# Second attention weighted in two passes, and the last expert layer's loads, routing, gathers and sums put in another order

**Profile.** The page is one execution under the profiler, slowest core; times in us unless marked ns, Lnnn a source line. Parts: engine busy times, 40 slices in busy tenths (PEclk is TensorE's granted clock), DMA queues, the critical chain, the costliest instruction groups (busy, mean ns, idle before and its releaser), DMA issues. The chain is left out here.

```text
span 1616.5 us, 29673 instructions
## 1 busy us (share of the span) xinstructions
PE 1373.0 (85%) x9235; PEld 1214.9 (75%) x9267; DVE 1088.5 (67%) x2906; ACT 893.3 (55%) x2258; POOL 570.9 (35%) x801
## 2 busy tenths in 40 slices
PE   3899999999999999996799995688998996318991
PEld 2799989898999999895599995567777775117881
DVE  6676767676776767676455555589999896385443
ACT  5455555565655556555344445577777774335550
POOL 4121323223232322231356650354444441006771
PEclk8899999999999999998799997889999998558996
DMA  3000000000000000000100000765434403602335
GB/s 128 13 8 1 21 1 19 0 19 0 19 0 19 0 0 19 0 1 1 53 14 27 13 0 27 219 78 69 52 52 52 52 0 92 175 3 85 101 104 176
DMA packets 62926, 69.38 MB, mean 43 GB/s; under 512 B 5601, under 2 KB 58001, under 8 KB 62865
## 3 DMA queue, kind: packets, MB, share of 16 engines
q1 hardware_dynamic: 57488, 53.93, 15.2%
q0 software_dynamic: 5376, 14.69, 2.9%
HBM read 51.82 MB, written 16.78 MB: 42 GB/s over the span
## 5 line engine op out<-in xcount | busy, mean ns | idle before, releaser
L454 POOL TENSOR_TENSOR l0a_probs<-l0a_probs,a_inverse 128x128 f32<-128x128 f32 x64 | 25.7, 402 | 512.1 <-DVE a_inverse L761 512.1
L663 ACT ACTIVATE l0a_probs<-a_score,a_shift 128x128 f32<-128x128 f32 (+3 forms) x256 | 134.2, 527 | 70.0 <-DVE a_shift L756 64.0
L1403 ACT ACTIVATE a_probs<-a_score,a_shift 128x128 f32<-128x128 f32 (+3 forms) x256 | 134.5, 528 | 53.6 <-DVE a_shift L1472 53.6
L751 DVE CUSTOM_DVE_ANT_0 a_score<-a_score,l0c_causal_row 128x128 f32<-128x128 f32 (+3 forms) x256 | 123.4, 503 | 4.2 <-PE a_score L51 1.7
L1483 DVE TENSOR_TENSOR a_pT_lo<-a_turn,a_pT_hi 128x384 fp32r<-128x384 f32 (+1 forms) x192 | 111.9, 594 | 18.0 <-ACT a_pT_hi L1414 17.0
L769 DVE TENSOR_TENSOR a_pT_lo<-a_turn,a_pT_hi 128x384 fp32r<-128x384 f32 (+1 forms) x192 | 114.9, 599 | 13.4 <-ACT a_pT_hi L673 11.8
L1468 DVE TENSOR_REDUCE a_peak<-a_score 128x1 f32<-128x128 f32 (+3 forms) x256 | 118.8, 485 | 4.3 <-PE a_score L1317 4.3
L673 ACT CAST a_pT_hi<-a_turn 128x384 fp32r<-128x384 f32 (+1 forms) x192 | 97.4, 511 | 42.2 <-PE a_turn L544 41.3
L1302 POOL TENSOR_SCALAR a_probs<-a_probs,a_inverse 128x256 f32<-128x256 f32 (+2 forms) x192 | 110.3, 592 | 0.0
L456 POOL TENSOR_SCALAR l0a_probs<-l0a_probs,a_inverse 128x256 f32<-128x256 f32 (+2 forms) x192 | 109.9, 590 | 0.0
L917 POOL TENSOR_TENSOR m_hT_lo<-m_square,m_hT_hi 128x512 fp32r<-128x512 f32 x64 | 81.5, 1296 | 74.4 <-ACT m_hT_hi L1013 74.4
(11 more groups left out here) (301 smaller groups left out, 5062.7 us busy)
## 6 DMA issues: line engine op xcount, KB each, us to landing
l_qs<-qk_parts SPq DMA_DIRECT2D x56, 128.0 KB, 4.7
l_ks<-qk_parts SPq DMA_DIRECT2D x56, 128.0 KB, 8.6
qk_parts<-p_parts SPq DMA_DIRECT2D x16, 384.0 KB, 2.6
l1f_up_lo<-in_L_ffn_w_dram SPq DMA_DIRECT2D x4, 1408.0 KB, 11.4
l1mc_picked<-choice_outs SPq DMA_DIRECT2D x8, 512.0 KB, 7.3
all_x<-in_L_attn_x_dram SPq DMA_DIRECT2D x4, 512.0 KB, 5.7
l0a_w_raw<-in_L_attn_Wk_dram SPq DMA_DIRECT2D x8, 256.0 KB, 2.7
l0a_w_raw<-in_L_attn_Wv_dram SPq DMA_DIRECT2D x8, 256.0 KB, 3.3
```

Source lines behind the costliest of these rows:

```text
L663: last = act.activation(probs[u % 2][:, TRI[i]:TRI[i] + (i + 1) * P], score_bank[bank][:, col:col + (i + 1) * P], ACT.Exp, bias=shift[:, u ...
L751: last = dve.tensor_tensor_reduce(out=rows, in0=rows, in1=causal_row[:, SEQ - (i + 1) * P:], scale=1.0, scalar=LOWEST, op0=ALU.add, op1=AL ...
L1403: last = act.activation(probs[u % 4][:, TRI[i]:TRI[i] + (i + 1) * P], score_bank[bank][:, col:col + (i + 1) * P], ACT.Exp, bias=shift[:, u ...
```

**Old kernel.**

| | us |
|---|---|
| median of 3 runs (lowest, highest) | 1620.81 (1619.07, 1621.74) |
| profiled execution, its own time | 1618.24 |
| its span in the trace | 1616.5 |
| span 1080 to 1320 (second attention): busy PE, DVE, ACT, POOL | 217.4, 218.8, 183.5, 107.9 |
| first instructions of the last layernorm phase, of the routing phase | 1360.9, 1405.4 |
| VectorE's last split in the routing phase ends | 1449.8 |
| first matmul of the experts' up projection | 1460.9 |

**Computes.**

```python
x = x + L0_attn(layernorm(x))
x = x + L0_ffn(layernorm(x))            # 8 experts, top 2, relu squared
x = x + L1_attn(layernorm(x), w_qkv, w_out)
x = x + L1_ffn(layernorm(x), gate_w, w1, w3, w2)

def L1_attn(x, w_qkv, w_out):           # 16 heads of 16, causal
    q, k, v = split(x @ w_qkv)
    scores = (q / sqrt(16)) @ k.T       # masked above the diagonal
    return (softmax(scores) @ v) @ w_out

def L1_ffn(x, gate_w, w1, w3, w2):      # 16 experts, hidden 176, top 2
    probs = softmax(x @ gate_w)
    top_w, top_i = top_k(probs, 2); top_w /= sum(top_w)
    return sum over the two experts e of a token: top_w * ((silu(x @ w1[e]) * (x @ w3[e])) @ w2[e])
```

**Change tried.** In the second attention the rows of the value operand are laid out for four heads with the high and the low part side by side (`both_parts`), so one matmul with the high part of the probabilities makes both products, and a second one multiplies their low part with `high_part`; the two output rows of a feature meet in the projection, whose weight rows are loaded twice. The output bank is therefore read twice for each half of 8 heads (`output_high`, `output_low`), and each projected tile takes six matmuls instead of three. GpSimd copies the high part to its second place. The scale of the scores goes into the query weights, and VectorE's maximum is written negated, in place of a maximum and a separate scaling.

In the last expert layer the rows have four places, and their store is issued ahead of the weights, which are loaded late. In the routing phase the first half of the up weights is split later, by ScalarE and GpSimd; four index tables are BF16; the table of rows is read ahead of the list of experts; and the first four gathers are issued there. The phase of the sums is gone: SyncE and VectorE do its work at the end of the experts' phase.

The diff, cut:

```diff
-        places = 2
+        places = 2 if rows_dram is None else BATCH
...
                     sp.dma_start(rows_dram[b * SEQ:(b + 1) * SEQ, :].rearrange("(t p) d -> p t d", p=P),
-                                 xn[:, b % places, :, :]).then_inc(rows_stored[b % places], 16)
-                for i in range(places):
-                    sp.wait_ge(rows_stored[i], 16 * BATCH // places)
+                                 xn[:, b % places, :, :]).then_inc(rows_stored, 16)
+            if late_loads:
+                late_loads(sp)
+            if rows_dram is not None:
+                sp.wait_ge(rows_stored, 16 * BATCH)
 
...
-                    if rows_dram is not None:
-                        act.wait_ge(rows_stored[b % places], 16 * (b // places))
...
+        rows = w_out.rearrange("(g h d) n -> h d g n", g=GROUPS, d=DH1)
+        for h in range(GROUP):
+            for part in range(2):
+                at = (2 * h + part) * DH1
+                sp.dma_start(self.w_out[at:at + DH1, :, :], rows[h]).then_inc(self.out_loaded, 16)
...
+            act.activation(w[0][:, :, 0:DM], raw[:, :, 0:DM], ACT.Identity, scale=SCALE1).then_inc(w_high, 1)
+            act.copy(w[0][:, :, DM:], raw[:, :, DM:]).then_inc(w_high, 1)
...
+            dve.scalar_tensor_tensor(w[1][:, :, 0:DM], raw[:, :, 0:DM], SCALE1, f32(w[0][:, :, 0:DM]), ALU.mult,
+                                     ALU.subtract).then_inc(w_split, 1)
+            dve.tensor_tensor(w[1][:, :, DM:], raw[:, :, DM:], f32(w[0][:, :, DM:]), ALU.subtract).then_inc(w_split, 1)
...
-        GAP = BT * P + DH1
-        placed = tuple(m.sb(n, [P, HALF * GAP], F32R) for n in ("placed_hi", "placed_lo"))
+        GAP = BT * P + 2 * DH1
+        both_parts, high_part = (m.sb(n, [P, HALF * GAP], F32R) for n in ("both_parts", "high_part"))
...
-        oT = m.pair("oT", [P, SEQ])
-        peak = m.sb("peak", [P, 4, BT])
+        oT = m.pair("oT", [P, 2, SEQ])
...
 
+        def placed_of(stack, group, part):
+
+            heads = stack[:, :].rearrange("p (h g) -> p h g", h=HALF)[:, group * GROUP:(group + 1) * GROUP, 0:BT * P]
+            return heads.rearrange("p h (k c) -> p h k c", k=BT)[:, :, :, part * DH1:(part + 1) * DH1]
+
...
+            def copy_high(s, group):
+
+                pool.wait_ge(placed_high, 2 * s + group + 1)
+                pool.nop(nofuse=True)
+                to, src = high_of(high_part, group), high_of(both_parts, group)
+                pool.tensor_copy(to, src).then_inc(high_copied, 1)
+
             with pool.Fori(0, HALVES) as s:
...
             def weigh(w, k):
-                at = w * BT * P + k * P
-                return split_matmul(pe, out_bank[:, k * P:], both(placed, slice(None), slice(at, at + P)),
-                                    both(pT[w % 2], slice(None), slice(KEY_AT[k], KEY_AT[k] + (BT - k) * P)),
-                                    w == 0 and k == 0, w == HALF - 1 and k == BT - 1)
+                at = w // GROUP * GROUP * GAP + w % GROUP * BT * P + k * P
+                high, low = both(pT[w % 2], slice(None), slice(KEY_AT[k], KEY_AT[k] + (BT - k) * P))
+                pe.matmul(out_bank[:, k * P:], both_parts[:, at:at + P], high, start=w % GROUP == 0 and k == 0, stop=False)
+                return pe.matmul(out_bank[:, k * P:], high_part[:, at:at + P], low, start=False,
+                                 stop=w % GROUP == GROUP - 1 and k == BT - 1)
 
             def project(s, j):
 
                 for t in (2 * j, 2 * j + 1):
-                    last = split_matmul(pe, proj_bank[:, t % 2 * DM:(t % 2 + 1) * DM], both(oT, slice(None), slice(t * P, (t + 1) * P)),
-                                        tuple(x[:, bass.ds(s % 2, 1), :].rearrange("p a d -> p (a d)") for x in w_pair), True, True)
+                    for group in range(2):
+                        weights = tuple(x[:, bass.ds(s % 2 * 2 + group, 1), :].rearrange("p a d -> p (a d)") for x in w_pair)
+                        last = split_matmul(pe, proj_bank[:, t % 2 * DM:(t % 2 + 1) * DM],
+                                            both(oT, slice(None), group, slice(t * P, (t + 1) * P)), weights, group == 0, group == 1)
...
                 pe.wait_ge(turn_read, 3 * g + 3)
-                if w % (HALF // 2) == 0:
-                    pe.wait_ge(values_placed, 2 * s + 1 + w // (HALF // 2))
+                if w % GROUP == 0:
+                    pe.wait_ge(values_placed, 2 * s + 1 + w // GROUP)
+                    pe.wait_ge(high_copied, 2 * s + 1 + w // GROUP)
+                if w == GROUP:
+                    pe.wait_ge(out_read, 2 * s + 1)
...
+                                          ACT.Exp, bias=shift[:, u % 4, c:c + 1], accum_out=total[:, u % 4, c:c + 1])
                 last.then_inc(exp_done, 1)
...
+                first = isinstance(s, int) and s == 0
+                if w == GROUP:
+                    output_high(2 * s + 1)
+                if w == 0 and not first:
+                    output_high(2 * s)
...
-                    act.wait_ge(weighed, HALF * (s + 1))
-                    act.copy(oT[0][:, :], out_bank[:, :]).then_inc(out_high, 1)
-
-            act.wait_ge(w_loaded, 16)
+
+            def output_high(n):
+                act.wait_ge(weighed, GROUP * n)
+                act.copy(oT[0][:, bass.ds((n - 1) % 2, 1), :].rearrange("p a t -> p (a t)"), out_bank[:, :]).then_inc(out_high, 1)
+
+            act.wait_ge(w_loaded, 16 * 2 * GROUP)
             act.copy(w_pair[0][:, :, :], w_raw[:, :, :]).then_inc(w_high, 1)
...
-                last.then_inc(peaks, 1)
-                dve.wait_ge(peaks, 3 * g + bank + 1)
-                lo, hi = STATS_OF_BANK[bank]
-                dve.tensor_scalar(shift[:, u % 4, lo:hi], peak[:, u % 4, lo:hi], -SCALE1, None, ALU.mult).then_inc(shift_ready, 1)
+                    last = dve.reduce_max(shift[:, u % 4, c:c + 1], score_bank[bank][:, col:col + (i + 1) * P], AX.X, negate=True)
+                last.then_inc(shift_ready, 1)
+
+            def output_low(n):
+                dve.wait_ge(out_high, n)
+                high, low = (x[:, bass.ds((n - 1) % 2, 1), :].rearrange("p a t -> p (a t)") for x in oT)
+                dve.tensor_tensor(low, out_bank[:, :], f32(high), ALU.subtract).then_inc(out_read, 1)
 
...
+                if w == GROUP:
+                    output_low(2 * s + 1)
+                if w == 0 and not first:
+                    output_low(2 * s)
                 if turning:
...
                     place(s + 1, 0, 2 * s + 2)
-                if w == HALF - 1:
-                    dve.wait_ge(out_high, s + 1)
-                    dve.tensor_tensor(oT[1][:, :], out_bank[:, :], f32(oT[0][:, :]), ALU.subtract).then_inc(out_read, 1)
...
 
-    def start(self, sp, router, ups, down):
+    def start_router(self, sp, router):
         sp.dma_start(self.router[:, :, :], router.rearrange("(k p) e -> p k e", p=P)).then_inc(self.router_loaded, 16)
+
+    def start(self, sp, ups, down):
...
         self.put_at = m.sb("put_at", [P, mix.slot_tiles], mybir.dt.uint32)
-
-
-def route_phase(nc, mix, loads, up_high, up_split, xnT, ident, to):
+        self.rows = m.sb("rows", [P, RING, DM])
+        self.loaded = [m.sem(f"rows_loaded{i}") for i in range(RING)]
+
+    def gather(self, pool, s, rows_dram):
...
-        row_ids = m.sb("row_ids", [P, P])
-        choice_code = m.sb("choice_code", [P, CHOICES])
+        tile_ids = m.sb("tile_ids", [P, SLOTS], BF16)
+        row_ids = m.sb("row_ids", [P, P], BF16)
...
+        row_words = m.sb("row_words", [P, CHOICES * P // 2])
+        row_hit = row_words[:, :].bitcast(BF16).rearrange("p (c r) -> p c r", c=CHOICES)
+        ended = row_words[:, 0:SLOTS * EX].rearrange("p (s e) -> p s e", e=EX)
         tile_hit = m.sb("tile_hit", [P, CHOICES, SLOTS], BF16)
...
+                pool.wait_ge(up_done, n + 1)
+                pool.tensor_tensor(low, f32(low), f32(high), ALU.subtract).then_inc(up_split, 1)
+            pool.wait_ge(places_ready, 1)
+            for n in range(RING):
+                to.gather(pool, n, rows_dram)
 
...
 
-            act.wait_ge(loads.up_loaded, loads.up_count)
-            high_pieces(pieces[:EARLY])
...
             act.activation(probs[:, :, :], probs[:, :, :], ACT.Exp).then_inc(exp_ready, 1)
-            high_pieces(pieces[EARLY:])
+            act.wait_ge(loads.up_loaded, loads.up_count)
+            high_pieces(pieces[:EARLY])
             act.wait_ge(tile_marked, 1)
             act.wait_ge(tables_ready, TABLES + 1)
             act.activation(marks[:, :, 1, :], tile_hit[:, :, :], ACT.Identity, scale=row_code[:, 0:1]).then_inc(rows_coded, 1)
+            high_pieces(pieces[EARLY:])
 
...
-            low_pieces(pieces[:EARLY], 0)
-
...
+            dve.scalar_tensor_tensor(put_f[:, 0, :], table[:, 0, :], float(P), table[:, 1, :], ALU.mult, ALU.add)
+            mine(dve.scalar_tensor_tensor(put_f[:, 1, :], table[:, 0, :], 0.0, own_row[:, :], ALU.is_equal, ALU.mult))
```

(105 more changed lines are left out.)

64 lines of the change are left out of this document (17 added, 47 removed).

**Forecast.** It took TensorE and VectorE, both busy nearly throughout, to bound the second attention, and SyncE's weight issue the last layernorm phase. 1620.8 - 24 - 11.5 - 7 gave about 1578 us, 8 times in 10 between 1562 and 1592.

**Effect.** The kernel now needs 1.2% less time.

The changed kernel takes 1601.49 us (median of 4 runs, 1595.96 to 1602.49) against 1620.07 us before (median of 4 runs), a ratio of 0.9877 with a 95% interval of 0.9853 to 0.9902: 18.6 us faster, where 42.5 us were forecast. The profiled execution took 1601.02 us, its span is 1599.2 us.

The account below looks back on a forecast made before the run.

Parts of the forecast that it names:

- second reading of the output bank: Second attention: a second output split would cost VectorE about 0.09 us a head of busy time.
- Routing: forecast 0: Routing phase: its logits are bound by TensorE, so moving the weight splits behind them gains nothing, 0 us.
- The small terms there: Routing phase: +1 us for a later list of experts, perhaps 1 us back from BF16 tables.
- the list of experts behind the table: Routing phase: the list is now read after the table of rows, costing +1 us.
- The BF16 tables: Routing phase: index tables in BF16 give perhaps 1 us back.
- Second attention: forecast -24 us: Second attention: TensorE and VectorE each about 0.4 us shorter a head, taken as 0.37 us for each of 64 heads.
- the doubled projection: Second attention: more projection matmuls on TensorE give back about 0.18 us a head of its saving.
- my strongest way to the other side: Second attention: GpSimd's copy and second output reading add 0.9 us wait a head, +58 us, kernel 1660 us; slower given 0.03.
- The gross saving: Second attention: dropping one of three weighting products takes 0.55 us a head off TensorE.
- Last layernorm phase: forecast -11.5 us: Last layernorm phase: ScalarE's 25.02 us store wait goes; SyncE's 19.4 us weight issue then sets the end, -11.5 us.
- The end: forecast -7 us: Last put to first read: the phase change goes, the put's 0.97 us issue and about 2.5 us landing stay, -7 us.
- The sums: End of the kernel: VectorE's sums stay as they were, no change.

**Why the prediction was wrong.**

The direction was right and each named gain exists; the sum was -42.5 us, and the measured time fell by 18.6. Two steps failed, and they are the main cause. The routing phase, forecast to stay as long as it was, grew from 44.75 to 55.37 us, because subtractions given to GpSimd held up VectorE: without them it took 45.89 us. In the second attention a second reading of the output bank, priced as busy time, is a chain that costs 1.26 us in every eight heads.

**Routing: forecast 0, measured +10.6 us. This step failed.** I reasoned that moving the first weight splits behind the logits gains nothing, and never asked what GpSimd's subtractions would run beside. They held up VectorE's chain. While GpSimd subtracted 2 x 2816 columns (12.19 us), VectorE's cast of 32 ids took 3.65 us and the first of its two comparisons 6.28 us, against 0.18 and 0.42 us before. The cast ended at the end of GpSimd's first instruction, the comparison 0.3 us behind the end of the second. With the splits put back to ScalarE and VectorE ahead of the logits, and all else of the change kept, the phase took 45.89 us, the cast 0.18 us and both comparisons 0.76 us, and the kernel 1593.5 us instead of 1601.5. Putting them back moves ScalarE's two casts too, but ScalarE had ended them 0.16 us before VectorE's slow cast began, and it made two such casts in the same place in the kernel before, with no delay. In five kernels that kept GpSimd's subtractions the cast took 3.64 to 3.65 us and the comparison 6.28 us. VectorE's sixteen index searches, which ran beside GpSimd's first subtraction, kept their 0.17 us each. The Trainium skill, "SBUF — State Buffer", section "Who interferes with whom", says that a VectorE instruction with two inputs in SBUF contends with a GpSimd instruction that reads SBUF, and that one with at most one such input, outside the two-port modes, does not; it lists the cast among those that can take a two-port mode. By that rule, the trace agrees: the comparisons read two tables in SBUF, an index search streams one. The same section of the Trainium skill calls the shared ports an exclusive lock; the cast's end at 1405.25, at the seam of GpSimd's two instructions, fits that. VectorE's splits in the attention, with one input in PSUM and one in SBUF, kept their 0.69 us with GpSimd busy for half of the time. That it is this port, and not another thing of GpSimd's subtractions, is argued from these rows and the Trainium skill; what the runs show is that the subtractions are the cause.

The small terms there came about as forecast. With the splits put back the phase was still 1.1 us longer than before, where the list of experts behind the table was allowed 1 us; that share was not tested alone. The BF16 tables, allowed 1 us of gain, gave nothing: the comparisons that make the row marks took 4.62 us in four, before and after, and the tile marks 1.76 us.

**Second attention: forecast -24 us, measured -14.4 us. The saving was real; the term that failed is the second reading of the output bank.** I took 0.37 us a head for all 64, a saving of 0.55 us on TensorE less 0.18 us for the doubled projection, and so 2.96 us in eight heads; the second reading entered as 0.09 us a head of VectorE's busy time. Eight heads fell from 37.59 to 36.15 us, by 1.44.

- The second reading is a chain: ScalarE's cast (0.61 us) and VectorE's split (0.68 us) stand between the last weighting matmul of one group of four heads and the first of the next, since this kernel has one output bank, and TensorE waits 1.07 us for them. With the bank read only once in eight heads (all eight summed in it, the second reading left out), the head at that place took 3.62 us instead of 4.88 and eight heads 34.89 us, 2.70 under the kernel before, where 2.96 was forecast. So the reading accounts for 1.26 of the 1.52 us that were missing, and the whole attention took 288.4 us without it, 25.4 under the kernel before. As a wait, at 0.9 us in every head, the reading stood only in my strongest way to the other side, together with GpSimd's copy; that was far too large.
- The doubled projection was charged rightly, 1.44 us in eight heads: with the second group's three matmuls a tile left out, eight heads took 34.73 us, 1.42 less, all of it in the two heads in which TensorE projects.
- The gross saving was a little too large: 1.44 + 1.26 + 1.42 = 4.12 us in eight heads, against 4.4. A head without a projection fell by 0.39 us, from 3.90 to 3.51, and needed both cuts for it: with the negated maximum alone it took 3.68 us, with two-pass weighting alone 3.96 us. I gave the gain to whichever engine saves less, and the runs fit that. Two-pass weighting without VectorE's relief took 1623.9 us, with all the rest of the change in it, against 1620.9 us for the kernel before, and the negated maximum without two-pass weighting took 1607.4 us, 5.9 above the changed kernel.

The step that failed is to price a handover between engines by its busy time: both leaders were at 91% before and are at 83 and 84% after, and the difference is waiting.

**Last layernorm phase: forecast -11.5 us, measured -8.9 us. Right in mechanism, somewhat too large.** ScalarE's 25.02 us of waiting went, and SyncE's issue of the weights sets the phase's end, as forecast. It began 14.9 us into the phase, not 13.6: the last rows were out and their store issued at 1363.46, the weights from 1363.87 on. It lasted 20.2 us, not 19.4.

**The end: forecast -7 us, measured -7.1 us. The sum is right, in part by luck.** From the last put to the first read back 10.84 us became 2.51 us, 8.3 less where 7 was forecast, since the put's 0.97 us of issue was counted beside its landing of about 2.5 us, and the two together are 2.5. The sums, forecast to stay as they were, came 1.2 us longer; among them VectorE now waits 0.93 us for a read.

**Not forecast: +2.5 us ahead of the second attention.** Much of this is spread between executions. From the start to the first scores it was 1047.2 us before and 1049.7 us after, and 1044.5 to 1048.3 us in four other kernels whose program up to there is that of the changed one. What can belong to the change lies in the projection: from its first matmul to the first scores it was 45.9 us before, 48.0 after, and 47.0 to 47.8 in those four. In the 14 us from 997 us on TensorE's mean granted clock was 0.61 of full speed against 0.74 before, so it stood longer at 1.2 GHz and less at 2.4; in the 22 us ahead it had been busy for 10.1 us, against 9.9. The rows of the windows view, first before and then after:

```profile
997.00:1011.00 14.00, 9.71 (x48) 8.79 (x49) 4.93 (x6) 5.56 (x10) 0.00 (x0) 0.74 0.01 2
```

```profile
997.00:1011.00 14.00, 9.31 (x40) 8.57 (x41) 3.27 (x5) 4.25 (x10) 0.00 (x0) 0.61 0.01 2
```

The kernel before has one trace, and what lengthened the projection was not tested.

**What to carry to other kernels.**

Before work goes to an idle GpSimd, look at what VectorE runs in that time: a long GpSimd instruction on SBUF data can hold back small VectorE operations of a serial chain for its whole length (here one of 0.42 us for 6.28), so give it a stretch in which VectorE waits anyway. When two engines are both near 90% in a pipeline, cutting one alone gains little (here 0.7 of 37.6 us), or loses if it adds work to the other; price the heads one by one, those with a projection or a bank handover apart from the rest. A smaller group for one accumulator bank buys a handover per group: count cast, split and the bank's idle time as one chain, not as busy time.

**What the runs showed of the hardware.**

- GpSimd's subtraction of 2816 float32 columns took 6.1 us, VectorE's 3.1 us.
- A VectorE cast of 32 columns, 0.18 us alone, took 3.65 us beside it, and a comparison of 256 columns with both inputs in SBUF 6.28 us instead of 0.42; index searches of 16 columns kept their 0.17 us.
- A comparison with all operands BF16, one of them repeated along the columns, took as long as with float32 inputs (4.62 us for four of 1024 columns).
- SyncE was busy for 20.2 us with issuing six weight transfers of 8448 KB in all; a phase that must wait for the issue is bound by it, even when nobody needs the data yet.
- In some executions the second attention had single stretches in which TensorE's granted clock was lower (mean 0.83 over 10 us); a head at such a place took 8.48 us instead of 6.93 with the same code.
